# Loading most of tile 0 while the last chunk is mixed

## What was changed

The scratch is laid out by image first, and the rows of `w_pow` are ordered to match, which makes GpSimd write it with a stride of four words. The table is cut in two, so that `h_in` lies only over the part (`table_rest`) that the chunks do not read. Tile 0's rows of the first 15 chunks are loaded once those chunks are stored. The last chunk's store is split: the 8 partitions that hold tile 0's images go first, the other 120 behind them, and the last four rows of each image are loaded when the first store has landed. All loads of a tile are cut into one for each image. TensorE begins the first Q product when the first half of the split rows is there.

```diff
--- before.py
+++ after.py
@@ -49,8 +49,8 @@
 TWO_PI = 6.2831854820251465
 UNDER_TWO_PI = 6.283185005187988
 
-COLS = {"x1": (0, 16), "x2": (16, 16), "y1": (32, 16), "y2": (48, 16), "p1": (64, 4), "p2": (68, 4), "ar": (72, 1), "ai": (73, 1)}
-J = 74
+COLS = {"x1": (0, 16), "x2": (16, 16), "y1": (0, 16), "y2": (16, 16), "p1": (32, 4), "p2": (36, 4), "ar": (40, 1), "ai": (41, 1)}
+JX, JR = 32, 42
 
 XC, YC, PC, AC = slice(0, 16), slice(16, 32), slice(32, 36), slice(36, 37)
 JM = 37
@@ -96,10 +96,10 @@
             return ctx.enter_context(nc.semaphore(name))
 
 
-        h0_dram = nc.dram_tensor("h0_scratch", (L1, IMAGES, T, L2), F32, kind="Internal").ap()
+        h0_dram = nc.dram_tensor("h0_scratch", (IMAGES, L1, T, L2), F32, kind="Internal").ap()
         h1_dram = nc.dram_tensor("h1_scratch", (TILES, P, L), F32, kind="Internal").ap()
         wf_dram = nc.dram_tensor("wf_scratch", (JS, P, QUADS * 2 * 4 * OB), F16, kind="Internal").ap()
-        h0_rows = h0_dram.rearrange("a c h l -> a (c h) l").rearrange("a (n p) l -> n p a l", p=P)
+        h0_rows = h0_dram.rearrange("(n c) a h l -> n c h a l", c=IMGS)
 
 
         weights = sb("weights", [P, PIECES, 2, L], F16)
@@ -136,7 +136,8 @@
 
         A = carver()
         w_stage = A(F32, STAGES, L)
-        table = A(F32, T, J)
+        table_rest = A(F32, T, JR)
+        table_x = A(F32, T, JX)
         abslog, phase = A(F32, T), A(F32, T)
         gr, gi, g_t1, g_t2, g_t3 = (A(F32, T) for _ in range(5))
         gp1, gp2, gp_t = (A(F32, T, L1) for _ in range(3))
@@ -147,7 +148,7 @@
         c_in = A(F32, STAGES, HC, 2, IMAGES)
 
         A2 = carver()
-        A2(F32, STAGES * L + T * J + 7 * T + 3 * T * L1 + JM)
+        A2(F32, STAGES * L + T * (JX + JR) + 7 * T + 3 * T * L1 + JM)
         turns, turns_abs, powers = (A2(F32, T, JM) for _ in range(3))
 
         B = carver()
@@ -213,7 +214,7 @@
         S = {n: sem(n) for n in (
             "const_loaded ab_loaded c_loaded_0 c_loaded_1 c_loaded_2 c_loaded_3 w_loaded_0 w_loaded_1 w_loaded_2 w_loaded_3 o_loaded_0 o_loaded_1 o_loaded_2 o_loaded_3 table_step turns_ready table_sin logs_ready powers_ready table_ready gp_ready "
             "q1_ready q2_ready w_mult wt_mult w_ready mixed h0_copied h0_stored_0 h0_stored_1 w_hi w_lo "
-            "h_loaded dq_masked dq_termed dq_sum ln_step var_ready rstd_ready xn_ready xt_pe xt_hi xt_lo "
+            "h_first h0_first h_loaded dq_masked dq_termed dq_sum ln_step var_ready rstd_ready xn_ready xt_pe xt_hi xt_lo "
             "q_pe q_scaled q_rotated qt_pe qt_hi qt_lo q_stacked k_pe k_scaled k_rotated kt_pe kt_hi kt_lo k_stacked "
             "v_pe v_hi_ready v_lo_ready s_pe s_masked s_max s_sub s_exp s_summed inv_ready s_normed pt_pe pt_hi pt_lo av_pe "
             "ot_hi ot_lo wo_pe h1_ready res_loaded h1_stored zeros_ready "
@@ -253,9 +254,9 @@
         def v_image(bank, i):
             return bank[i * T:i * T + T, :].rearrange("p (h d) -> p h d", d=HD)
 
-        def col(name):
+        def col(name, rows=slice(0, P), at=slice(0, T)):
             s, n = COLS[name]
-            return slice(s, s + n)
+            return (table_x if name[0] == "x" else table_rest)[rows, at, s:s + n]
 
 
         @block.sync
@@ -284,7 +285,7 @@
 
             def mixer_store(n, par):
                 sp.wait_ge(S["h0_copied"], 2 * n + 2)
-                sp.dma_start(h0_dram[:, :, bass.ds(n * HC, HC)].rearrange("a c h l -> (a c) h l"),
+                sp.dma_start(h0_dram[:, :, bass.ds(n * HC, HC)].rearrange("c a h l -> (c a) h l"),
                              h0_stage[:, par]).then_inc(S[f"h0_stored_{par}"], 16)
 
             for n in range(STAGES):
@@ -292,22 +293,43 @@
             for m in range(STAGES):
                 load_piece(m, m, True)
 
-            def four_chunks(g, last=False):
+            def four_chunks(g):
 
                 for k in range(STAGES):
                     n = STAGES * g + k
-                    if not last:
-                        load_c_chunk(n + STAGES, k)
+                    load_c_chunk(n + STAGES, k)
                     load_piece(n + STAGES, k)
                     mixer_store(n, k % 2)
             with sp.Fori(0, CHUNKS // STAGES - 1) as g:
                 four_chunks(g)
-            four_chunks(CHUNKS // STAGES - 1, last=True)
-            for par in range(2):
-                sp.wait_ge(S[f"h0_stored_{par}"], 16 * CHUNKS // 2)
+            n, rows = CHUNKS - STAGES, (CHUNKS - 1) * HC
+            for k in range(STAGES - 1):
+                load_piece(n + STAGES + k, k)
+                mixer_store(n + k, k % 2)
+            load_piece(n + STAGES + STAGES - 1, STAGES - 1)
+            sp.wait_ge(S["h0_stored_0"], 16 * CHUNKS // 2)
+            sp.wait_ge(S["h0_stored_1"], 16 * (CHUNKS // 2 - 1))
+
+            def first_rows(c, r0, r1):
+
+                sp.dma_start(h_in[c * T + r0:c * T + r1].rearrange("p (a l) -> p a l", a=L1),
+                             h0_dram[c, :, r0:r1].rearrange("a h l -> h a l")).then_inc(S["h_first"], 16)
+            for c in range(IMGS):
+                first_rows(c, 0, rows)
+            first = IMGS * L1
+            last_rows = h0_dram[:, :, rows:T].rearrange("c a h l -> (c a) h l")
+            sp.wait_ge(S["h0_copied"], 2 * CHUNKS)
+            sp.dma_start(last_rows[0:first], h0_stage[0:first, 1]).then_inc(S["h0_first"], 16)
+            sp.dma_start(last_rows[first:P], h0_stage[first:P, 1]).then_inc(S["h0_stored_1"], 16)
+            sp.wait_ge(S["h0_first"], 16)
+            for c in range(IMGS):
+                first_rows(c, rows, T)
+            sp.wait_ge(S["h0_stored_1"], 16 * CHUNKS // 2)
 
             def load_h(t):
-                sp.dma_start(h_in.rearrange("p (a l) -> p a l", a=L1), h0_rows[t]).then_inc(S["h_loaded"], 16)
+                for c in range(IMGS):
+                    sp.dma_start(h_in[c * T:(c + 1) * T].rearrange("p (a l) -> p a l", a=L1),
+                                 h0_rows[t, c]).then_inc(S["h_loaded"], 16)
 
             def stack(src, dst, order, t, stacked, s_hi, s_lo):
 
@@ -347,7 +369,9 @@
                 store_h1(t)
 
             def load_res(t):
-                sp.dma_start(h_res.rearrange("p (a l) -> p a l", a=L1), h0_rows[t]).then_inc(S["res_loaded"], 16)
+                for c in range(IMGS):
+                    sp.dma_start(h_res[c * T:(c + 1) * T].rearrange("p (a l) -> p a l", a=L1),
+                                 h0_rows[t, c]).then_inc(S["res_loaded"], 16)
 
             def store_h1(t):
                 sp.wait_ge(S["h1_ready"], 2 * t + 2)
@@ -386,7 +410,6 @@
             def load_c(t):
                 sp.dma_start(hc[t % SLOTS], h1_dram[t]).then_inc(S[f"hc_loaded_{t % SLOTS}"], 16)
 
-            load_h(0)
             load_pieces(CHUNKS + STAGES, 3 * KT)
             load_words(0)
             load_lut(0)
@@ -496,10 +519,13 @@
             def body(t, att, qkv, ln, j, odd):
                 u = t + 1
                 if qkv:
-                    pe.wait_ge(S["xt_lo"], 2 * u + 2)
+                    if att:
+                        pe.wait_ge(S["xt_lo"], 2 * u + 2)
                     if att and not (isinstance(t, int) and t == 0):
                         pe.wait_ge(S["h1_ready"], 2 * t - 1)
                     product(G[0], x_t, Q, 0, S["q_pe"], FRONT)
+                    if not att:
+                        pe.wait_ge(S["xt_lo"], 2)
                 if att and qkv:
                     pe.wait_ge(S["q_stacked"], 16 * 12 * (t + 1))
                     pe.wait_ge(S["k_stacked"], 16 * 12 * (t + 1))
@@ -660,7 +686,7 @@
             pe.wait_ge(S["xn_ready"], 1)
             pe.wait_ge(S["h0_copied"], 2 * CHUNKS)
             transpose8(h_in, M[2], M[3], S["xt_pe"])
-            pe.wait_ge(S["xt_lo"], 2)
+            pe.wait_ge(S["xt_lo"], 1)
             pe.wait_ge(S["w_lo"], 2 * KT)
             body(-1, False, True, False, 0, 0)
             body(0, True, True, True, 0, 1)
@@ -710,13 +736,13 @@
             re, im, both = slice(0, N), slice(N, P), slice(0, P)
 
             def sine(name, rows, m, sign):
-                nc.scalar.activation(table[rows, :, col(name)], turns[rows, :, m], ACT.Sin,
+                nc.scalar.activation(col(name, rows), turns[rows, :, m], ACT.Sin,
                                      scale=sign * UNDER_TWO_PI).then_inc(S["table_sin"], 1)
 
             def cosine(name, rows, m, sign):
 
                 bias_at = half_pi[rows, 0:1] if sign > 0 else half_pi[rows, 1:2]
-                nc.scalar.activation(table[rows, :, col(name)], turns_abs[rows, :, m], ACT.Sin, bias=bias_at,
+                nc.scalar.activation(col(name, rows), turns_abs[rows, :, m], ACT.Sin, bias=bias_at,
                                      scale=-sign * UNDER_TWO_PI).then_inc(S["table_sin"], 1)
 
             act.wait_ge(S["turns_ready"], 1)
@@ -1026,18 +1052,18 @@
             st.link(V.tensor_tensor(g_t1, g_t1, g_t3, ALU.add))
             st.link(V.reciprocal(g_t1, g_t1))
 
-            def times_powers(first, n, m):
```

(26 more changed lines are left out.)

## What the kernel has to compute

```python
# h: token mixer with two images to a tile of 128 rows (32 images x 64 channels x 1024 positions)
A = exp(A_abslog + 1j * A_phase); dtA = log(A)
Cc = (x[..., 0] + 1j * x[..., 1]) * (A - 1.0) / dtA
h = 2.0 * einsum('chn,hnl->chl', Cc, exp(dtA[:, :, None] * arange(1024))).real
# attention with residual: 32 heads of 32, causal, rotary positions
u = layernorm(h)
q, k, v = rotary(u @ wq.T), rotary(u @ wk.T), u @ wv.T
h = h + softmax(causal(q @ k.T * 32 ** -0.5)) @ v @ wo.T
# quantised product with residual
u = layernorm(h)
w_l, w_h = dequant_kbit(qweight, lut4, 4), dequant_kbit(qweight, lut8, 8)
h = h + where(norm(u) > 64.0, u @ w_h.T, u @ w_l.T) + bias
```

## Baseline

| | before |
|---|---|
| median of 3 runs | 1115.55 us (1114.97 to 1116.44) |
| time of the profiled execution | 1114.83 us |
| its span in the trace | 1113.0 us |
| TensorE busy | 1039.9 us (93%) |
| VectorE busy | 844.0 us (76%) |
| ScalarE busy | 512.8 us (46%) |
| GpSimd busy | 603.0 us (54%) |

### One profiled run, no edit

The page is one execution under the profiler, slowest core; times in us unless marked ns, Lnnn a source line. Parts: engine busy times, 40 slices in busy tenths (PEclk is TensorE's granted clock), DMA queues, the critical chain, the costliest instruction groups (busy, mean ns, idle before and its releaser), DMA issues.

```text
span 1113.0 us, 21202 instructions
## 1 busy us (share of the span) xinstructions
PE 1039.9 (93%) x7392; PEld 554.1 (50%) x7392; DVE 844.0 (76%) x1607; ACT 512.8 (46%) x833; POOL 603.0 (54%) x518
## 2 busy tenths in 40 slices
PE   0795979999999999999999999999999988999998
PEld 0674435455555555554545555554545444455553
DVE  8997897768696868777686968687776867877764
ACT  6455555463645445454536354454545453222221
POOL 1673557474655647374746556473747463645441
PEclk9998989999999999999999999999999998999999
DMA  3587431322323132313223231323141247342301
GB/s 102 205 295 258 171 77 34 116 51 67 77 72 75 51 84 80 86 31 117 47 68 74 74 75 49 85 78 89 28 120 47 70 113 285 152 152 76 114 39 76
DMA packets 59420, 110.13 MB, mean 99 GB/s; under 512 B 14192, under 2 KB 32752, under 8 KB 59376
## 3 DMA queue, kind: packets, MB, share of 16 engines
q1 hardware_dynamic: 59376, 109.56, 31.7%
HBM read 51.85 MB, written 31.59 MB: 75 GB/s over the span
## 4 chain that ended last, share of the span: by engine, by line
PE 44%; DVE 23%; POOL 13%; issue 11%; ACT 3%; DMA 2%; SPq 2%; POOLq 0%; DVEq 0%; ACTq 0%
PE bank L461 24%; PE bank L684 13%; POOL s_work L1529 7%; PE bank L452 4%; POOL s_work L1538 4%; DVE s_work L1255 3%; DVE s_work L1099 3%; DVE s_weights L1077 2%; DMA s_work<-h_scratch 2%; POOL s_work L1533 2%; DVE s_work L1224 1%; SPq L320 1%; ACT s_work L826 1%; DVE s_weights L1083 1%; DVE s_work L1231 1%
## 5 line engine op out<-in xcount | busy, mean ns | idle before, releaser
L461 PE MATMUL bank<-s_weights,s_work 128*128 128x512 f16 x3072 | 692.6, 381 | 5.2 <-DVE s_work L1112 4.7
L461 PEld LDWEIGHTS bank<-s_weights,s_work 128*128 128x128 f16 x3072 | 293.0, 98 | 339.5 <-DVE s_work L1112 5.3
L1529 POOL TENSOR_TENSOR s_work<-s_work 128x512 f32<-128x512 f32 x240 | 317.3, 1322 | 91.6 <-ACT s_work L845 79.8
L845 ACT ACTIVATE s_work<-s_work 128x512 f32<-128x512 uint16 x256 | 178.7, 716 | 127.9 <-POOL s_work L1529 74.2
L684 PE MATMUL bank<-s_weights 128*128 128x512 f16 x672 | 147.5, 379 | 0.0
L819 ACT ACTIVATE s_work<-s_work 128x512 f32<-128x512 f32 x64 | 40.4, 631 | 159.2 <-POOL s_work L1533 159.2
L1143 DVE SCALAR_TENSOR_TENSOR s_work<-bank,s_work 64x512 f16<-64x512 f32 x64 | 44.0, 688 | 78.9 <-ACT s_work L790 78.4
L684 PEld LDWEIGHTS bank<-s_weights 128*128 128x128 f16 x672 | 65.6, 98 | 76.3
L1533 POOL TENSOR_TENSOR s_work<-s_work 128x512 f32<-128x512 f32 x64 | 66.7, 1042 | 65.1 <-DVE s_work L1227 65.1
L1255 DVE TENSOR_SCALAR s_work<-s_work 128x512 uint16<-128x512 uint16 x256 | 96.5, 436 | 2.1 <-ACT s_work L845 2.0
L1516 POOL TENSOR_TENSOR s_work<-s_work,s_eps 128x1 f32<-128x1 f32 x16 | 5.3, 334 | 152.6 <-DVE s_work L1122 152.6
(11 more groups left out here) (117 smaller groups left out, 1188.3 us busy)
## 6 DMA issues: line engine op xcount, KB each, us to landing
s_work<-h_scratch SPq DMA_DIRECT2D x48, 512.0 KB, 4.0
s_work<-s_work SPq DMA_DIRECT2D x384, 64.0 KB, 2.0
s_work<-in_w_t SPq DMA_DIRECT2D x32, 512.0 KB, 4.3
h_scratch<-s_work SPq DMA_DIRECT2D x32, 512.0 KB, 2.9
out_h<-s_work SPq DMA_DIRECT2D x16, 512.0 KB, 2.6
wf_scratch<-s_work SPq DMA_DIRECT2D x7, 896.0 KB, 6.1
s_weights<-wf_scratch SPq DMA_DIRECT2D x7, 896.0 KB, 12.0
s_work<-in_c_t SPq DMA_DIRECT2D x16, 128.0 KB, 2.6
```

What stands on the lines that cost most here:

```text
L461: last = nc.tensor.matmul(bank[:, :], x[:, xp, k], w(k, wp, half), start=(k == 0 and n == 0), stop=(k == KT - 1 and n == 2))
L845: nc.scalar.activation(dq_term[:, v % 2] if v else dq_w, dq_mask[:, v % 4], ACT.Copy, scale=dq_lut[:, v:v + 1]).then_inc(S["dq_termed"], 1)
L1529: Gp.tensor_tensor(dq_w, dq_w, dq_term[:, v % 2], ALU.add).then_inc(S["dq_sum"], 1)
```

## Expected

It took one line of waits from the last chunk's store to Q as the bound: 2.1 us sooner rows, gated by a weight piece perhaps 1.3 us earlier, 1.4 us in all, giving 1114.1 us, range 1112.0 to 1117.2.

## Timing with the edit

The kernel needs nearly the same time, 0.22% more.

The change made the kernel slower by 0.22%: 1117.53 us at the median of 20 runs (1115.84 to 1119.75) against 1115.2 us of 20 runs of the kernel before (1113.65 to 1116.71), ratio 1.0022, 95% interval 1.0016 to 1.0028. The profiled execution took 1117.49 us, its span is 1115.7 us; TensorE is busy for 1042.0 us, VectorE for 843.0, ScalarE for 513.2, GpSimd for 604.0. TensorE's busy time is 2.1 us longer (1039.9 before), those of the other engines are within 0.2% of before; so what this execution lost is not waiting alone.

The account below looks back on a forecast made before the run.

Parts of the forecast that it names:

- the extra issues have slack in the later tiles: Tile loads after tile 0: the extra issues of loads cut in two were to have slack; no size given.
- The gain of 1.4 us at the front: Between the mixer's last chunk and the attention part's first products: 1.4 us won in all.
- the last weight piece would land 1.3 us earlier: Before ScalarE's first split of x: with half a megabyte less queued, the last weight piece lands perhaps 1.3 us earlier.
- The rows themselves were to come 2.1 us sooner: Tile 0 after the last chunk: small store, two issues and load take some 4.5 us in place of 6.6.
- The gate itself: Before the split of x: ScalarE's last weight piece, waiting for its load until 108.13, limits the gain.
- what is won there should be kept: VectorE's work on weights carries the chain to about 155 us, so what is won before it should be kept.
- Q on the first half: First Q product: starting on one half spares TensorE about 0.8 us, but VectorE needs both halves first.
- The way to 1121 us: Mixer: GpSimd's strided products overrun some 0.25 us of slack a chunk, costing 7 us, less the gain: 1121 us.
- The price of that way, 0.45 us a chunk: Mixer chunks: GpSimd products half as long again would cost about 0.45 us a chunk, 7 us over the mixer.

## Afterwards

### Why the prediction was wrong

**Main cause.** The change cuts each load of a tile into two transfers, and that costs time in the last turn before tile 15. The change lost 0.22%; with whole loads, and so without GpSimd's stride, which was free (below), it lost 0.09% (ratio 1.0009, 1.0000 to 1.0018), so 0.13%, about 1.4 us, goes with the cut by the medians. With only the last two loads of the kernel before cut, that kernel took 1116.64 us against 1114.88, ratio 1.0019 (1.0009 to 1.0028). In this turn the sync queue is the chain of waits: it issues 24 stacked transfers, the load of tile 14 into `h_res`, seven transfers of the dequantised weights, and then the load of a finished tile, for which VectorE's next normalisation waits. Two issues of 256 KB took 1.34 us of the queue where one of 512 KB took 0.58, and the seven issues behind them took 3.7 to 5.4 us in the seven traces with the cut and 3.5 to 3.6 in the three without. From the load into `h_res` to that normalisation it was 22.6 to 25.3 us with the cut and 22.0 to 22.2 without (22.91 and 22.06 for the change and the kernel before). Each of these is one execution. What the longer seven issues add is open: with the new layout and its cut loads alone, on the kernel before, they took 5.04 us and the stretch 22.80, with only the last two loads cut 4.89 and 23.99. Why they grow behind a cut load wasn't tried.

**The step that failed: the extra issues have slack in the later tiles.** In the loop they do. From the first weight transposes of the loop at 202.18 us to those at 866.56 it took 664.4 us before, 664.65 in the change, and 664.5 in the kernel before with all loads from tile 1 on cut. In the last turn there is no slack, and the page of the profile could have said so: its chain gives 1% to the issues of the stacked transfers, and 2% to loads from the scratch. The Trainium skill has the rule: "DMA: Bandwidth & Descriptors", section "Rules for kernel authors", tells its readers not to bother with two transfers to disjoint partition halves and to use one of 128 partitions, since the halves share the same engines. These traces agree that nothing is won: a whole load landed 4.1 us (into `h_in`) and 3.8 us (into `h_res`) after its issue at the median, a half 3.7 and 3.8, and the second half is issued some 0.65 us later. Each half also takes the queue longer than the whole: 0.63 against 0.38 us at the median for the loads into `h_in`.

**The gain of 1.4 us at the front.** It came out at 0.2 to 0.4 us where VectorE did not wait for words (below). The step that failed is that the last weight piece would land 1.3 us earlier with half a megabyte less in the queue. The pieces are asked for behind the wait for the last store, and that store landed later. Tile 0's large loads now stood ahead of it: the small store of 32 KB took 3.3 us from its issue to the small loads (a 64 KB transfer lands in 2.0), the rest 4.0 us to land (2.65 before). That the large loads are the reason was not tried by itself. So the pieces were asked for at 103.29 and not at 101.11, and nearly all of what the smaller load won was given back: in a trace of the change with only Q's start put back, whose mixer ended as before, the split began at 108.94 (109.09 before) and VectorE went on at 110.92 (111.16). With whole loads and the words loaded early besides, the change took 1.0001 of before (0.9992 to 1.0009): the early rows have no gain that can be measured.

The rows themselves were to come 2.1 us sooner, 4.5 us for store and loads in place of 6.6; the terms as they were named (two landings of 2.0, two issues of 0.4) make 4.8. From the last store's issue to VectorE's start on tile 0 it was 6.67 us before, 5.51 in the change and 6.08 in the trace with only Q's start put back. The gate itself, ScalarE's conversion of that piece, was named rightly. That what is won there should be kept was less sure than it looked: TensorE took up the products again 44.2 to 44.3 us after VectorE went on in eight traces, but 43.2 after in two of the kernel before with later loads cut, where a front that was 1.1 us late had caught up by 155.5 us.

**A wait that the prediction had not seen.** The words of the first dequantisation step stand on the queue behind four pieces, and so they were asked for at 105.27, 1.8 us later than before. In the profiled execution of the change they landed 7.0 us after their issue, and VectorE waited 1.25 us for them. In two other traces with the early rows and words as late (Q's start put back; whole loads) they landed after 5.6 and 5.3 us and nobody waited. But those two executions were the fastest of their kernels' runs (1115.41 against a median of 1117.54, and 1114.20 against 1115.81), so the wait may be the common case. Loading the words early took the change from 1.0022 to 1.0013 of before (1.0004 to 1.0022), and the change with whole loads from 1.0009 to 1.0001 (0.9992 to 1.0009). That is 0.08 to 0.09% by the medians both times, which would be the rest of the loss; each is within the intervals, so its share stays open.

**Q on the first half.** That it would not move the end was right within the intervals: with Q waiting for both halves the change took 1.0030 of before (1.0018 to 1.0043), no faster and not clearly slower than the change as it is (1.0022).

**GpSimd's stride.** The way to 1121 us, that its strided products hold up every chunk, did not come: they took 1.15 us at the median (1.06 before), and the new layout with cut loads took 1.0026 of before where cut loads without it took 1.0027. The price of that way, 0.45 us a chunk for products half as long again, was too low by the prediction's own rows: two products took 3.02 us there, and the change gives both of them the stride, so half as much again less 0.25 us of slack is 1.26 us a chunk.

### What to carry to other kernels

Before a transfer is cut in two, look in the chain of waits for stretches in which the issuing queue itself is the chain, above all in the code that runs once at the end of a loop: slack in the turns of the loop says nothing of the last one. A load that was moved earlier gained next to nothing here, since the next loads on the same queue still stood behind the wait that it was moved across; ask which issue comes later for it. When a change has a headline and a side effect of its layout, run the side effect alone on the kernel before: here that showed the larger cost. And see where a profiled execution stands among its kernel's runs before a wait in it, or the lack of one, is taken for the rule.

### What the runs showed of the hardware

Half a load took the queue longer than a whole one. The issues of loads into `h_in` in the trace of the kernel before (128 partitions, 512 KB) and of the kernel after (64 partitions, 256 KB), duration in ns at minimum, median and maximum:

```profile
L310 SPq DMA_DIRECT2D s_work<-h_scratch x16: 378/383/462, 100.6 to 824.9; - x16
```

```profile
L331 SPq DMA_DIRECT2D s_work<-h_scratch x30: 598/630/728, 109.7 to 827.6; - x30
```

TensorE's rate in the mixer's first two chunks rose at different times in kernels with the same instructions there. It starts after 32 us of idle with pairs of matmuls 0.85 us apart and goes on with pairs 0.43 us apart: two to one, as its two clock levels of 1.2 and 2.4 GHz are. The last of the slow pairs began at 35.3 us in the kernel before, and at about 38 in the change and in two kernels whose mixer is that of before (the later loads cut, and the last two cut), so it is not the change that sets it. With the late step the mixer ended about 1 us later: the last store was issued at 98.84 in the change and at 98.84 and 98.96 in those two kernels, at 97.87 before. From the trace of before with the later loads cut, timeline, and the windows' row of that stretch (PE, PEld, DVE, ACT, POOL busy us, granted clock, DMA share, GB/s):

```profile
32.64 1.22 PE L446 MATMUL bank<-s_work 128*128 128x256 f32 x2 [32.64 <-DVE s_work L1111]
...
37.07 1.06 PE L447 MATMUL bank<-s_work 128*128 128x256 f32 x2
37.92 0.95 PE L446 MATMUL bank<-s_work 128*128 128x256 f32 x2
38.70 0.59 PE L447 MATMUL bank<-s_work 128*128 128x256 f32 x2
```

```profile
32.50:38.50 6.00, 5.86 (x14) 4.69 (x15) 6.00 (x6) 0.60 (x1) 1.01 (x1) 1.00 0.33 109
```

The granted clock in that row is 1.00, so the record of the clock doesn't show the slower pairs at all; the spacing of the matmuls does. That the clock is what slows them is thus inferred from the two-to-one spacing alone. At TensorE's restart at 155 to 157 us the record does show a lower clock (0.60 before, 0.53 in the change over the first products).
